# Softmax sums over keys: folded by VectorE in turned squares instead of by a product with ones

## What was changed

The product with ones, its copy on ScalarE and the constant `ones` go. In their place VectorE reduces `prob_sum` in turned squares of 32x32 (`fold_sums`: each of four groups of 32 partitions is summed), turns the result, and SP sends it through DRAM; when it is back, VectorE adds the four groups and inverts (`invert_sums`). The last two steps, which were inverted in place, now go the same way. In even steps one subtraction less is made by VectorE (blocks 0 and 2 instead of 0, 4 and 6), and TensorE makes that many fourth products more. The order of SP's transfers is changed to suit.

```diff
-    BY_VECTOR = ((0, 4, 6), (0, 2))
+    BY_VECTOR = ((0, 2), (0, 2))
...
-        if r == 2 - half and s > 0:
-            before.append(("den", s - 1))
...
-            def sums(use):
-                s = use[1]
-                w, filled = fill(use)
-                pe.wait_ge(probs_summed, 7 * s + 7)
-                for h in (0, 1):
-                    last = mm(w[own[h], :], ones[:, :], prob_sum[s % 2][:, h, :], start=True, stop=True, tile_position=col[h])
-                last.then_inc(filled, 1)
...
-            def copy_sums(s):
-                above(act, normalised, s - 1)
-                is_filled(act, ("den", s))
-                sa.copy(inv[s % 2][:, :], extra[:, :]).then_inc(extra_read, 1)
...
-            def invert_flat(s):
+            def fold_sums(s):
+                dve.wait_ge(probs_summed, 7 * s + 7)
+                above(dve, inv_stored, 16 * s)
+                v.tensor_reduce(group_sums, prob_sum[s % 2][:, :, :].rearrange("p h (b i) -> p (h b) i", i=SQ), AX.X, ALU.add,
+                                apply_transpose=True).then_inc(group_summed, 1)
+                dve.wait_ge(group_summed, s + 1)
+                v.transpose(sums_turned, group_sums).then_inc(folded, 1)
+
+            def invert_sums(s):
                 dve.wait_ge(sums_loaded, 16 * (s + 1))
-                v.reciprocal(sums_flat[:, :], sums_flat[:, :]).then_inc(flat_inverted, 1)
+                v.tensor_reduce(sums_flat, sums[0:SQ, :].rearrange("b (g i) -> b i g", g=P // SQ), AX.X, ALU.add).then_inc(combined, 1)
+                dve.wait_ge(combined, s + 1)
+                v.reciprocal(sums_flat, sums_flat).then_inc(flat_inverted, 1)
...
-                    if r == 0 and s > 1 and not inverted_in_place(s - 2):
-                        invert_flat(s - 2)
-                    if r == 2 and s == NS - 1:
-                        for c in range(4):
-                            invert(NS - 2, c)
+                    if r == 0 and s > 1:
+                        invert_sums(s - 2)
+                    if r == 2 - half and s > 0:
+                        fold_sums(s - 1)
+                    if r == 3 and s == NS - 1:
+                        invert_sums(NS - 2)
```

More of the change, by code:

```diff
@@ L28, in gated_attention_kernel @@
     max_d = nc.dram_tensor("max_scratch", (2 * (HALF // P), P // SQ, SQ), F32, kind="Internal").ap()
-    sum_d = nc.dram_tensor("sum_scratch", (2, HALF), F32, kind="Internal").ap()
+    sum_d = nc.dram_tensor("sum_scratch", (P // SQ, 2 * HALF // SQ, SQ), F32, kind="Internal").ap()
     inv_d = nc.dram_tensor("inv_scratch", (2, HALF), F32, kind="Internal").ap()
@@ L75, in gated_attention_kernel @@
                 FILLS += part
-    FILLS += [("den", NS - 1), ("turn_x", NP - 1), ("ffn", NP - 1)]
+    FILLS += [("turn_x", NP - 1), ("ffn", NP - 1)]
     number = {use: i for i, use in enumerate(FILLS)}
     fill_number = {use: i for i, use in enumerate(u for u in FILLS if u[0] != "quant")}
-    BY_VECTOR = ((0, 4, 6), (0, 2))
+    BY_VECTOR = ((0, 2), (0, 2))
     def by_vector(s, j):
@@ L125, in gated_attention_kernel @@
         max_rep = [sb(f"max_rep{z}", [P, 2, HALF]) for z in (0, 1)]
-        sums_flat = sb("sums_flat", [P, 2 * HALF // P])
+        sums, turned_sums = sb("sums", [P, P]), sb("turned_sums", [P, SQ])
+        group_sums, sums_turned, sums_flat = sums[:, 0:SQ], turned_sums[:, :], turned_sums[0:SQ, :]
         inv = [sb(f"inv_sum{z}", [P, HALF]) for z in (0, 1)]
@@ L132, in gated_attention_kernel @@
         ident = sb("ident2", [P, P])
-        ones = sb("ones", [P, DH])
         neg_eye = sb("neg_eye", [P, QT])
@@ L139, in gated_attention_kernel @@
         stats = sb("stats", [P, 6, B, NB])
-        eps, spare = sb("eps", [P, 1]), sb("spare", [P, 1])
-        exponent = sb("exponent", [P, 1])
+        small = sb("small", [P, 3])
+        eps, spare, exponent = (small[:, k:k + 1] for k in range(3))
         quant = [sb(f"quant{z}", [P, D]) for z in (0, 1)]
@@ L190, in gated_attention_kernel @@
         subtracted = sem("subtracted")
+        group_summed, folded = sem("group_summed"), sem("folded")
         sums_stored, sums_loaded = sem("sums_stored"), sem("sums_loaded")
-        flat_inverted, inv_stored, inv_loaded = sem("flat_inverted"), sem("inv_stored"), sem("inv_loaded")
+        combined, flat_inverted = sem("combined"), sem("flat_inverted")
+        inv_stored, inv_loaded = sem("inv_stored"), sem("inv_loaded")
         highs_ready, lows_ready = sem("highs_ready"), sem("lows_ready")
@@ L195, in gated_attention_kernel @@
         pv_done, acc_read = sem("pv_done"), sem("acc_read")
-        inverted, normalised = sem("inverted"), sem("normalised")
+        normalised = sem("normalised")
         stored = [sem(f"stored{k}") for k in range(HP)]
         block = ctx.enter_context(nc.Block())
-        N_SET = 9
+        N_SET = 8
         first = {("x", 0, 0): scores[0][:, 0, :], ("q", 0, 0): acc[:, :], ("k", 0, 0): extra[:, :],
@@ L231, in is_read @@
             eng.wait_ge(extra_read, number[use] + 1)
-        def inverted_in_place(s):
-            return s >= NS - 2
         @block.sync
@@ L289, in store_sums, with store_inverse, spread_inverse @@
             def store_sums(s):
-                is_read(sp, ("den", s))
+                sp.wait_ge(folded, s + 1)
                 above(sp, sums_loaded, 16 * s)
-                for h in (0, 1):
-                    sp.dma_start(sum_d[h:h + 1, :], inv[s % 2][h * DH:h * DH + 1, :]).then_inc(sums_stored, 16)
+                sp.dma_start(sum_d.rearrange("g b i -> (g b) i"), sums_turned).then_inc(sums_stored, 16)
             def load_sums(s):
[L296 to L300, removed]
+                sp.wait_ge(sums_stored, 16 * (s + 1))
+                sp.dma_start(sums[0:SQ, :].rearrange("b (g i) -> b g i", g=P // SQ), sum_d.rearrange("g b i -> b g i")).then_inc(sums_loaded, 16)
+            def store_inverse(s):
                 sp.wait_ge(flat_inverted, s + 1)
                 above(sp, inv_loaded, 32 * s)
-                sp.dma_start(inv_d.rearrange("h (a b) -> (h a) b", b=2 * HALF // P), sums_flat[:, :]).then_inc(inv_stored, 16)
+                sp.dma_start(inv_d.rearrange("h (b i) -> (h b) i", i=SQ), sums_flat).then_inc(inv_stored, 16)
+            def spread_inverse(s):
                 sp.wait_ge(inv_stored, 16 * (s + 1))
+                above(sp, normalised, s - 1)
                 for h in (0, 1):
@@ L312, in _ @@
                     load_next_x(n // HP + 2)
-                if s > 1 and not inverted_in_place(s - 2):
+                if s > 1:
+                    store_inverse(s - 2)
                     spread_inverse(s - 2)
-                summed_already = half == 1
-                if s > 0 and summed_already and not inverted_in_place(s - 1):
-                    store_sums(s - 1)
                 store_maxima(s + 1)
                 load_maxima(s + 1)
-                if s > 0 and not summed_already and not inverted_in_place(s - 1):
+                if s > 0:
                     store_sums(s - 1)
-                if s > 0 and not inverted_in_place(s - 1):
                     load_sums(s - 1)
@@ L333, in _ @@
                     store_att(s - 2)
+            store_inverse(NS - 3)
             spread_inverse(NS - 3)
@@ L337, in _ @@
             sp.wait_ge(pv_done, KT * (NS - 2))
-            for p in range(HP, HP + 5):
-                load_att(p)
+            load_att(HP)
+            store_sums(NS - 2)
+            load_att(HP + 1)
+            load_sums(NS - 2)
+            load_att(HP + 2)
+            store_inverse(NS - 2)
+            load_att(HP + 3)
+            spread_inverse(NS - 2)
+            load_att(HP + 4)
             sp.wait_ge(scores_ready, KT * NS)
@@ L345, in _ @@
             sp.wait_ge(pv_done, KT * NS)
-            sp.wait_ge(probs_summed, (KT - 1) * NS)
-            for p in range(2 * HP, 3 * HP):
+            store_sums(NS - 1)
+            for p in range(2 * HP, 2 * HP + 2):
+                load_att(p)
+            load_sums(NS - 1)
+            for p in range(2 * HP + 2, 2 * HP + 4):
+                load_att(p)
+            store_inverse(NS - 1)
+            for p in range(2 * HP + 4, 2 * HP + 6):
+                load_att(p)
+            spread_inverse(NS - 1)
+            for p in range(2 * HP + 6, 3 * HP):
                 load_att(p)
@@ L451, in run @@
                     transpose_x(use)
-                elif kind == "den":
-                    sums(use)
                 elif kind == "turn":
@@ L586, in _ @@
                     post(p, half)
-            for use in (("den", NS - 1), ("turn_x", NP - 1), ("ffn", NP - 1)):
+            for use in (("turn_x", NP - 1), ("ffn", NP - 1)):
                 run(use)
@@ L727, in _ @@
                         high(("k", n + 1, 0))
[L728 to L731, removed]
+                    if s == 1 and r == 1:
+                        copy_square(("w",), ffn_wT)
                     if by_vector(s, 2 * r):
@@ L765, in _ @@
             copy_acc(NS - 1)
```

(9 more changed lines are left out.)

## The program it belongs to

```python
xn = layernorm(x)
Q, K, V = ((xn @ W).reshape(n, s, 16, 64) for W in (Wq, Wk, Wv))
attn = softmax(einsum('bshe,bthe->bsth', Q, K / 8), axis=2)     # over the keys t
A = gelu(einsum('bsth,bthe->bshe', attn, V).reshape(n, s, 1024))
s_ = xn + A @ Wpost
g = silu(quantised(xn) @ quantised(weight).T + bias)            # blocks of 32, a grid of 6-bit floats
x + s_ * g
```

## Baseline

| | before |
|---|---|
| median of 3 runs (lowest to highest) | 1434.59 us (1433.44 to 1434.70) |
| profiled execution: its own time, its span | 1434.44 us, 1432.7 us |
| PE busy | 1403.4 us (98%) |
| POOL busy | 1150.7 us (80%) |
| DVE busy | 1023.3 us (71%) |
| ACT busy | 805.9 us (56%) |
| mean granted clock of TensorE | 0.996 |

### Profiler output for the unedited kernel

One profiled execution on the slowest core, in us unless ns is written; L12 is line 12 of the kernel. 1 busy time (PEld: TensorE's weight loads), 2 busy tenths in 40 slices (PEclk: granted clock), 3 DMA queues, 4 the chain that ended last, 5 costly groups with the idle time before them and its releaser, 6 DMA issues.

```text
span 1432.7 us, 26455 instructions
## 1 busy us (share of the span) xinstructions
PE 1403.4 (98%) x10066; PEld 756.4 (53%) x10066; DVE 1023.3 (71%) x1377; ACT 805.9 (56%) x1123; POOL 1150.7 (80%) x549
## 2 busy tenths in 40 slices
PE   5899999999999999999999999999999999999998
PEld 3455555555555555555555554555555455555488
DVE  6777777777777777777777777777777777777432
ACT  2455675555556566555556666555556555555573
POOL 1588888888888888888888888888888888888930
PEclk9999999999999999999999999999999999999999
DMA  2011112111111111111111111111111110221471
GB/s 79 16 39 61 46 60 68 54 46 46 61 47 55 58 54 59 47 61 47 60 54 54 46 50 57 54 52 54 54 46 46 47 46 31 68 75 50 159 242 40
DMA packets 66833, 85.50 MB, mean 60 GB/s; under 512 B 26906, under 2 KB 40986, under 8 KB 66708
## 3 DMA queue, kind: packets, MB, share of 16 engines
q1 hardware_dynamic: 66708, 83.83, 18.0%
HBM read 68.34 MB, written 15.45 MB: 58 GB/s over the span
## 4 chain that ended last, share of the span: by engine, by line
PE 96%; DVE 2%; ACT 1%; POOL 1%; issue 0%; DMA 0%; SPq 0%; POOLq 0%; ACTq 0%
PE acc L512 31%; PE scores L493 24%; PE peaks L472 12%; PE extra L385 8%; PE scores L502 6%; PE extra L417 5%; PE extra L398 4%; PE scores L576 4%; DVE half_maxes L947 1%; PE extra L441 1%; POOL prob_sum L832 1%; PE extra L434 0%; PE extra L408 0%; DVE half_maxes L974 0%; PE scores L408 0%
## 5 line engine op out<-in xcount | busy, mean ns | idle before, releaser
L832 POOL TENSOR_TENSOR prob_sum<-prob_sum,probs 128x1024 f32<-128x1024 f32 x384 | 914.3, 2381 | 179.5 <-ACT probs L698 146.6
L947 DVE TENSOR_REDUCE half_maxes<-peaks 128x2 f32<-128x1024 f32 x504 | 616.5, 1223 | 313.9 <-PE peaks L472 310.6
L698 ACT ACTIVATE probs<-scores 128x1024 f32<-128x1024 f32 x357 | 354.9, 1023 | 405.1 <-PE scores L502 403.9
L512 PE MATMUL acc<-probs,vals 128*64 128x512 f32 x2048 | 486.3, 596 | 0.7 <-ACT raw L684 0.7
L512 PEld LDWEIGHTS acc<-probs,vals 128*64 128x64 f32 x2048 | 138.6, 137 | 243.4 <-issue 218.9
L472 PE MATMUL peaks<-k_hi,q_hi 64*128 64x512 f32 x1008 | 229.0, 448 | 3.8 <-DVE half_maxes L947 3.4
L493 PE MATMUL scores<-q_hi,k_hi 64*128 64x512 f32 x1024 | 203.7, 393 | 0.0
L493 PE MATMUL scores<-q_hi,k_lo 64*128 64x512 f32 x1024 | 202.3, 390 | 0.0
L493 PE MATMUL scores<-q_lo,k_hi 64*128 64x512 f32 x1024 | 202.0, 389 | 0.0
L472 PEld LDWEIGHTS peaks<-k_hi,q_hi 64*128 64x128 f32 x1008 | 95.2, 183 | 194.1 <-issue 89.2
L984 DVE TENSOR_TENSOR probs<-scores,max_rep 128x1024 f32<-128x1024 f32 x155 | 188.3, 1215 | 4.6 <-PE scores L493 4.6
(11 more groups left out here) (157 smaller groups left out, 1000.4 us busy)
## 6 DMA issues: line engine op xcount, KB each, us to landing
max_rep<-max_scratch SPq DMA_DIRECT2D x62, 512.0 KB, 3.6
inv_sum<-inv_scratch SPq DMA_DIRECT2D x124, 128.0 KB, 2.9
att_scratch<-att SPq DMA_DIRECT2D x48, 256.0 KB, 2.0
probs<-att_scratch SPq DMA_DIRECT2D x8, 512.0 KB, 7.6
max_scratch<-turned SPq DMA_DIRECT2D x252, 1.0 KB
xTs<-att_scratch SPq DMA_DIRECT2D x4, 512.0 KB, 4.7
out_dram<-xn SPq DMA_DIRECT2D x8, 256.0 KB, 2.3
max_rows<-max_scratch SPq DMA_DIRECT2D x126, 2.0 KB
```

The costliest lines, as they stand in the source:

```text
L512: last = mm(acc[own[h], :], vals[(s // 2) % 2][:, j, own[h]], probs[j][:, h, :], start=(k == 0), stop=(k == KT - 1), tile_position=col[h])
L698: sa.activation(probs[j][:, :, :], src[:, :, :], ACT.Exp, scale=DH ** -0.5).then_inc(probs_ready, 1)
L832: gp.tensor_tensor(prob_sum[s % 2][:, :, :], before[:, :, :], probs[order(s)[j]][:, :, :], ALU.add).then_inc(probs_summed, 1)
L947: v.tensor_reduce(half_maxes[:, :, f // 2, f % 2], peaks[:, :, :], AX.X, ALU.max).then_inc(peaks_read, 1)
```

## A guess before measuring

TensorE was taken to bound the kernel nearly everywhere (about 96% of the chain). Net 51 to 57 us less on it gives about 1381 us; with some 6 us of waits behind the fold, 1387 us, between 1376 and 1402.

## Timing with the edit

| | before | after |
|---|---|---|
| median (lowest to highest) | 1434.64 us (1433.44 to 1435.92) | 1419.30 us (1418.82 to 1419.78) |
| profiled span | 1432.7 us | 1417.6 us |
| PE, DVE, ACT, POOL busy | 98%, 71%, 56%, 80% | 96%, 77%, 54%, 81% |

A forecast was written before the change was run, and what follows sets the result against it.

The forecast's parts named there:

- What leaves TensorE: On TensorE, the product with ones goes: 64.5 us by the chain, 58 us by the timeline, over 64 steps.
- What TensorE gets: On TensorE, 31 even steps make one fourth product more, 0.225 us each, so 7 us.
- What the fold costs VectorE: Per step a 1.22 us reduction, 0.21 us turn and 0.3 us small operations, less 31 subtractions: some 72 us more.
- The wait behind the fold: In odd steps' short round VectorE is late for the next peaks; TensorE may wait 0.2 us a pair, 6 us.
- The way to the other side: The fold, ahead of reductions freeing the peaks buffer, holds TensorE 1.43 us each step, 92 us, ending at about 1473 us.
- The subtractions: On VectorE, 31 subtractions of 1.22 us fewer, one per even step; no wait named for the moved one.
- That fits on average: VectorE's some 72 us more on 1023 us busy fits, as its reductions idle 314 us for peaks.
- GpSimd: Needs about 18 us of a step shrinking to some 19.4 us; adds have slack of 180 us, so no wait.

## Looking back

### Why the prediction was right in its sizes and wrong in the time

The forecast was 1387 us (1376 to 1402); the kernel took 1419.3 instead of 1434.6. The direction was right, the gain a third of what was forecast. The main cause of the small gain is the order of VectorE's list. The change takes about 52 us off TensorE, and only 15 reach the time. Two operations on VectorE, the fold in round 1 of odd steps and a subtraction that moved to round 1 of even steps, make TensorE wait; with both put into other rounds, and no operation less on VectorE, the kernel took 1387.9 us, so 31 us were in their places. (A step is one pair of heads and one half of the query rows, even for the first half and odd for the second; it has four rounds of two blocks of scores each.)

- **What leaves TensorE: right.** The forecast took 0.91 to 1.0 us for each product with ones, 58 to 64 us. The two rounds that lost it are shorter by 0.85 us (odd round 1) and by 0.77 us (even round 2, which got a fourth product of 0.23 us in its place, so 1.0 us for the product with ones): 1.85 us a pair of heads, 59 us over 32 pairs.
- **What TensorE gets: right in sum.** One fourth product more (it takes the maximum off where VectorE does not subtract it) in each even step, 0.23 us, 7 us in all.
- **What the fold costs VectorE: right.** It takes 1.22 us and its turn 0.21, as forecast from the reduction and the turn that were there before, and VectorE became 70 us busier where 72 were forecast. The Trainium skill, Vector Engine (DVE) Microarchitecture Reference, section 3.8, The reshape front-end and per-opcode configuration, says that the transpose in front of the datapath sustains one element per cycle per lane; the trace agrees in so far as the turned reduction of 128x1024 took no longer than a plain one (1219 ns both), while no run here shows the cycle.
- **The wait behind the fold: right mechanism, size off by three.** The forecast named the short odd round and took 0.2 us a pair, 6 us in all. Odd round 2 took 4.99 us instead of 4.37, some 19 us over 31 pairs; it waits 0.8 us in 21 of the 27 odd steps looked at, and not in the six whose round 1 was 0.9 us longer for other work of TensorE. Subtraction, reduction, joining, turn, fold, turn and the next reduction run for 5.3 us without a pause before TensorE gets the peaks buffer back. Adding up those rows against the time from the subtraction to TensorE's next use of the buffer in the trace before (741.69 - 736.21 = 5.5 us, of which a pause of 1.05 us, in a round that was to become 0.9 us shorter) would have shown it: 5.3 us of work in 4.6 us. With the fold at the end of round 0, and nothing else moved, odd round 2 was back at 4.39 us and the kernel at 1406.4. The way to the other side that the forecast named, the fold holding TensorE for its whole 1.43 us in each step, did not come: it is 0.62 us, in odd steps alone; in even steps the round with the fold took 4.59 us, no more than the next round with as many products.
- **The subtractions: the step that failed.** The forecast counted them, one less in each even step, and put the wait behind the moved one at nothing, without a look at the rounds. The list went from blocks 0, 4 and 6 to 0 and 2: two left rounds 2 and 3, and one came into round 1, where VectorE makes the low parts of Q and of K (what the rounded operands leave over) that free the bank for the projections of K. The second projection then started 3.07 us behind the first instead of 2.63, and the first, which waits for the low part of Q, came only 0.09 us earlier for the product of 0.23 us that was saved ahead of it. The round took 6.49 us instead of the 5.86 that 6.09 less that product would make, another 19.5 us. With that subtraction made for block 6 instead, in round 3, and nothing else moved, round 1 was back at 6.08 us with its two fourth products, round 3 at 4.36, and the kernel at 1402.8.
- **The rest adds up.** A pair of heads took 41.65 us before and without new waits would take 41.65 - 1.85 + 0.23 = 40.0 us. The changed kernel takes 41.2, the one with both operations moved 40.16. The wait behind the fold, 19 us where 6 were forecast, and the one behind the moved subtraction, 19.5 us where none was, make up the 32 us between forecast and measurement.
- **"That fits on average": true, and no bound.** VectorE idled 311 us for peaks before and 227 us after; 77% busy, it still holds 18% of the chain.
- **GpSimd: right, from a wrong length of the step.** The forecast set 18 us of GpSimd's work against a step of some 19.4 us; a pair of 41.65 us makes 20.8 us a step before and 41.2 makes 20.6 after. The slack was larger than stated, and TensorE's waits after the change name no operation of GpSimd.

That a subtraction was taken away did matter: with all five a pair kept (blocks 0, 4 and 6 in even steps), and the fold, the kernel took 1424.6 us, and TensorE waited 17 us for the peaks in even rounds 2 and 3. Without the one for block 4 it took 1402.8 us.

### What to carry to other kernels

When work moves from the engine that bounds a kernel to one that has idle time, cost it at its place in the second engine's list: add up the rows from the operation ahead of it to the one that frees what the first engine wants next, and compare that with the first engine's time between the same two points, as it will be after the change. Where a list of places changes (here which blocks are subtracted), compare the places, not the number. A wait that comes once for each turn of a loop points to a place, and moving the operation to a round where its engine has a pause tests this at no change in work.

### What the runs showed of the hardware

A reduction with turned squares, read from SBUF, costs VectorE no more than a plain one of the same size, read from PSUM (1219 ns both for 128x1024). The small steps behind it are less small than the elements suggest: the reciprocal of 32x32 took 341 ns and the reduction of 32x128 to 32x32 took 362 ns, where the reciprocal of 128x8, with as many elements in all, took 193 ns. One of 128x32 in the kernel before, with four times as many, took 343 ns: in these rows the time goes with the elements of one partition. The Trainium skill, SBUF — State Buffer, section "Who interferes with whom", says that a VectorE reduction does not contend with GpSimd; the traces agree, as the 62 of GpSimd's adds over 128x1024 that ran beside a fold, which reads SBUF, took 2379 ns in the mean and the others 2381.
